# A two-layer graph network: units written out instead of looped, and the splitting of weights at the start and between the layers rebuilt

### What does this kernel compute?

```python
h = jnp.maximum(_layernorm(x, axis=-1), 0.0)
for l in range(L):                                     # L = 2
    m_left = jnp.einsum('bsh,oh->bso', h, W_left[l])
    m_right = jnp.einsum('bsh,oh->bso', h, W_right[l])
    u_left = jnp.einsum('bih,bjh->bij', h, m_left) / temper
    u_right = jnp.einsum('bih,bjh->bij', h, m_right) / temper
    u = u_left * adj_tri + u_left * diag_mask + u_right * jnp.swapaxes(adj_tri, 1, 2)
    delta_exp_u = jnp.exp(u) * adj
    attention = delta_exp_u / (jnp.sum(delta_exp_u, axis=2, keepdims=True) + 1e-10)
    h_lin = jnp.einsum('bsh,oh->bso', h, W_lin[l]) + b_lin[l]
    ctx = jnp.matmul(attention, h_lin)
    h = jax.nn.relu(_layer_norm(ctx, ln_a[l], ln_b[l]))
return x + h
```

### What does the change do?

Every engine's program is written out for all 32 units. The landing places for weights are seven instead of three (four more lie in the operand buffers of odd units, which are free at the start); in the exchange three are used. A chunk is split in four instructions per engine instead of seven. The host lays out weights and adjacency so that each load is contiguous. In the opening VectorE makes the low halves in place of GpSimd, GpSimd does its setup before the weight sums, and TensorE waits for that setup only ahead of its first use. The ScalarE read `u4` of the last third of a unit moves ahead of the two activations of the next rows.

```diff
-WEIGHT = {1: 0, 2: 1, 6: 2, 7: 3, 5: 4, 3: 5, 4: 6}
-SPLIT = (0, 1, 5, 4, 3, 2, 6)
+WEIGHT = {1: 0, 2: 1, 7: 2, 6: 3, 5: 4, 4: 5, 3: 6}
+STEPS = (slice(0, 2), slice(6, 7), slice(4, 6), slice(2, 4))
...
+        hop_flat = hops[1][:].rearrange("p o k r -> p (o k r)").bitcast(F32)
+        raw = ([raw_of(res[:].rearrange("p a h -> p (a h)")),
+                raw_of(v_hi[:].rearrange("p a h -> p (a h)").bitcast(F32)),
+                raw_of(v_lo[:].rearrange("p a h -> p (a h)").bitcast(F32))]
+               + [raw_of(hop_flat[:, 2 * H * i:2 * H * (i + 1)]) for i in range(4)])
+        W_SLOT = (0, 1, 2, 3, 4, 5, 6, 0, 1) + (0, 1, 2, 0, 0, 0, 0, 1, 2)
...
-        def all_units(eng, unit):
-            half = (NGROUP - 4) // 2
-            unit(0, 0, 0)
-            unit(1, 0, 1)
-            with eng.Fori(0, half) as i:
-                unit(2 * i + 2, 0, 0)
-                unit(2 * i + 3, 0, 1)
...
+        def all_units(unit):
+            for n in range(UNITS):
+                unit(n, n // NGROUP, n % 2)
...
-            if is_unit(n, 0):
-                return {0: (2, 0), 1: (2, 1), 2: (3, 0), 3: (3, 1), 5: (4, 0), 6: (4, 1), 8: (5, 0), 9: (5, 1),
-                        11: (6, 0), 12: (6, 1), 13: (7, 0), 14: (7, 1), 16: (8, 0), 17: (8, 1)}.get(slot)
...
+        CHUNKS = {
+            0: {0: (2, 0), 1: (2, 1), 3: (3, 0), 5: (3, 1), 7: (4, 0), 9: (4, 1), 11: (5, 0), 13: (5, 1),
+                14: (6, 0), 15: (6, 1), 16: (7, 0), 17: (7, 1), 18: (8, 0), 19: (8, 1)},
+            NGROUP - 1: {13: (9, 0), 14: (9, 1), 16: (10, 0), 17: (10, 1), 18: (11, 0), 19: (11, 1),
+                         22: (12, 0), 25: (12, 1), 33: (13, 0), 34: (13, 1)},
+            NGROUP: {5: (14, 0), 6: (14, 1), 11: (15, 0), 12: (15, 1), 16: (16, 0), 17: (16, 1),
+                     18: (17, 0), 19: (17, 1)}}
...
@@ load_chunk (SyncE) @@
-                if c < WCH:
-                    wait(sp, s_w_lo, 7 * (c - 2))
...
+                if W_BEFORE[c] >= 0:
+                    sp.wait_ge(s_w_lo, 4 * W_BEFORE[c] + 4)
                 for s in range(2):
...
+                    sp.dma_start(raw[W_SLOT[c]][:, s], w_chunks[c, :, s]).then_inc(s_w_in[W_SLOT[c]], 16)
...
@@ load_adj (SyncE) @@
-                sp.dma_start(mask[0:S, :, :], adjt[bass.ds(g * GG, GG), :, :].rearrange("g j i -> j g i")
-                             ).then_inc(s_adj_in, 16)
-                sp.dma_start(mask[S:P, :, :], adj[bass.ds(g * GG, GG), :, :].rearrange("g j i -> j g i")
-                             ).then_inc(s_adj_in, 16)
+                sp.dma_start(mask[:], adj_rows[g]).then_inc(s_adj_in, 16)
...
@@ unit (SyncE), unit 15 ("ends") and unit 16 ("begins") @@
+                if ends:
+                    load_chunk(9)
...
-                if ends:
-                    sp.wait_ge(s_p[4], 5 * n + 1)
-                    load_chunk(WCH)
...
-                if ends:
-                    load_chunk(WCH + 1)
+                if ends or begins:
+
+                    sp.wait_ge(s_av, 4 * n)
+                    load_chunk(10 if ends else 16)
+                    load_chunk(11 if ends else 17)
...
@@ opening (GpSimd): setup, then only sums @@
-            for i in (A11, A12):
-                for r in range(2):
-                    h_lo(r, i)
...
+            weight_sums(0, 0)
+            weight_sums(1, 0)
+            for i in (S1, S3, S2, S4):
+                for r in range(2):
+                    pool.wait_ge(s_lo, {S1: 8, S3: 6}.get(i, 0) or 8)
+                    h_sum(r, i)
...
@@ unit (ScalarE) @@
                 m_high(n, par, 2, 11)
+                chunk(19)
+                u4(n, par, 2)
                 if prep:
                     relu(r + 1, 0, nl)
                     relu(r + 1, 1, nl)
-                u4(n, par, 2)
                 m_high(n, par, 2, 22)
...
@@ weight_lo and the opening (VectorE) @@
+                for step in (2 * half, 2 * half + 1):
+                    dve.wait_ge(s_w_hi, 4 * c + step + 1)
+                    nc.vector.scalar_tensor_tensor(chunk_home(c, step, (w_lo, wv_lo)), chunk_step(c, step), W_SCALE,
+                                                   chunk_home(c, step, (w_hi, wv_hi)), ALU.mult, ALU.subtract
                                                    ).then_inc(s_w_lo, 1)
...
+            for r in range(2):
+                first_lo(r, A11)
+            weight_lo(0, 0)
+            weight_lo(1, 0)
+            for i in (A12, A21, A22):
+                for r in range(2):
+                    first_lo(r, i)
+            weight_lo(0, 1)
+            weight_lo(1, 1)
+            for i in (S2, S3, S1, S4):
+                for r in range(2):
+                    first_lo(r, i)
...
@@ m_p1, sums and the opening (TensorE) @@
                 if is_unit(n, 0):
-                    pe.wait_ge(s_w_lo, 14 * (i + 1))
+                    pe.wait_ge(s_w_lo, 8 * (i + 1))
...
             def sums(n):
+                if n == 0:
+                    pe.wait_ge(s_setup, 8)
...
-            pe.wait_ge(s_setup, 8)
             pe.wait_ge(s_clear, 2)
```

More of the change, by code:

```diff
@@ L39, in wait, with build @@
     eng.wait_ge(sem, count)
-def build(nc, x, adj, adjt, wt, b_lin, ln_a, ln_b, out):
-    GRAPHS, S, _ = adj.shape
+def build(nc, x, adj_rows, adj_pairs, w_chunks, b_lin, ln_a, ln_b, out):
+    NGROUP, _, GG, S = adj_rows.shape
     H = x.shape[1]
@@ L49, in build @@
     ROWS = PAIRS * P
-    GG = 2 * PAIRS
-    NGROUP = GRAPHS // GG
     UNITS = 2 * NGROUP
@@ L70, in build @@
         wv_lo = sb("wv_lo", [P, 7, HK, HALF], F16)
-        hop = [[sb(f"hop{i}_{o}", [P, K, 2 * P], F16) for o in range(8)] for i in range(2)]
+        hops = [sb(f"hop{i}", [P, 8, K, 2 * P], F16) for i in range(2)]
+        hop = [[hops[i][:, o] for o in range(8)] for i in range(2)]
         v_hi = sb("v_hi", [P, PAIRS, H], F16)
@@ L107, in raw_of @@
             return t.rearrange("p (s k c) -> p s k c", s=2, k=K)
-        raw = [raw_of(res[:].rearrange("p a h -> p (a h)")),
-               raw_of(v_hi[:].rearrange("p a h -> p (a h)").bitcast(F32)),
-               raw_of(v_lo[:].rearrange("p a h -> p (a h)").bitcast(F32))]
+        hop_flat = hops[1][:].rearrange("p o k r -> p (o k r)").bitcast(F32)
[4 more added lines that the diff above has]
+        W_SLOT = (0, 1, 2, 3, 4, 5, 6, 0, 1) + (0, 1, 2, 0, 0, 0, 0, 1, 2)
+        W_TURN = [W_SLOT[:c + 1].count(W_SLOT[c]) for c in range(2 * WCH)]
+        W_BEFORE = [max([b for b in range(c) if W_SLOT[b] == W_SLOT[c]], default=-1) for c in range(2 * WCH)]
         mask_flat = mask[:].rearrange("p g r -> p (g r)")
@@ L197, in build @@
         s_out = [sem(f"rows_stored{t}") for t in range(2)]
-        s_w_in = [sem(f"w_in{t}") for t in range(3)]
+        s_w_in = [sem(f"w_in{t}") for t in range(7)]
         s_blin = sem("blin_in")
         s_ab = sem("ab_in")
-        def all_units(eng, unit):
-            half = (NGROUP - 4) // 2
-            unit(0, 0, 0)
-            unit(1, 0, 1)
-            with eng.Fori(0, half) as i:
-                unit(2 * i + 2, 0, 0)
-                unit(2 * i + 3, 0, 1)
[L211 to L219, removed]
+        def all_units(unit):
+            for n in range(UNITS):
+                unit(n, n // NGROUP, n % 2)
         def is_unit(n, which):
-            return isinstance(n, int) and n == which
+            return n == which
         def has_before(n):
@@ L234, in before_layer @@
             return 0 if is_unit(n, NGROUP) else layer
-        def chunk_at(n, slot):
-            if is_unit(n, 0):
-                return {0: (2, 0), 1: (2, 1), 2: (3, 0), 3: (3, 1), 5: (4, 0), 6: (4, 1), 8: (5, 0), 9: (5, 1),
-                        11: (6, 0), 12: (6, 1), 13: (7, 0), 14: (7, 1), 16: (8, 0), 17: (8, 1)}.get(slot)
[L241 to L256, removed]
-            c %= WCH
[L258 to L266, removed]
+        CHUNKS = {
[5 more added lines that the diff above has]
+                     18: (17, 0), 19: (17, 1)}}
@@ new lines, in chunk_at, with chunk_home, chunk_step @@
+        def chunk_at(n, slot):
+            return CHUNKS.get(n, {}).get(slot)
+        def chunk_home(c, step, which):
+            c %= WCH
+            t = which[0] if c < K else which[1]
+            at = slice(c * P, (c + 1) * P) if c < K else slice((c - K) * P, (c - K + 1) * P)
+            return t[:, STEPS[step], :, at].rearrange("p a k c -> p (a k) c")
+        def chunk_step(c, step):
+            r = raw[W_SLOT[c]]
+            return (r[:, 0], r[:, 1, HK:K, :], r[:, 0], r[:, 1])[step]
@@ L274, in pair_rows @@
         def pair_rows(r):
-            return z if isinstance(r, int) and r == 1 else xr
+            return z if r == 1 else xr
         def piece_count(r, i):
-            if isinstance(r, int) and r < 2:
+            if r < 2:
                 return 2 * i + r + 1
@@ L352, in transpose @@
                 sp.sem_inc(s_carrier, 1)
-                buf, j = (0, r) if isinstance(r, int) and r < 2 else (place["buf"], place["pair"])
```

(182 more changed lines are left out.)

17 lines of the change are left out of this document (2 added, 15 removed).

### What did one profiled run look like?

The page is one execution under the profiler, slowest core; times in us unless marked ns, Lnnn a source line. Parts: engine busy times, 40 slices in busy tenths (PEclk is TensorE's granted clock), DMA queues, the critical chain, the costliest instruction groups (busy, mean ns, idle before and its releaser), DMA issues.

```text
span 2571.5 us, 57379 instructions
## 1 busy us (share of the span) xinstructions
PE 2310.5 (90%) x21568; PEld 1809.0 (70%) x21568; DVE 1826.3 (71%) x3328; ACT 948.8 (37%) x1791; POOL 1042.9 (41%) x1076
## 2 busy tenths in 40 slices
PE   1699999999999999999757999999999999999996
PEld 1577777777777777777635777777777777777774
DVE  4777777777676677777666777677777767777776
ACT  3533334333333333333433333334333333333331
POOL 6643344334344334334544444344334424433420
PEclk9899999999999999999978999999999999999998
DMA  7334343443344333334434444444544444554521
GB/s 172 86 72 89 94 100 87 96 90 78 80 104 96 85 94 73 88 95 99 108 78 117 115 112 108 113 112 115 120 119 99 119 99 112 119 117 118 127 78 56
DMA packets 536247, 259.56 MB, mean 101 GB/s; under 512 B 466592, under 2 KB 494240, under 8 KB 535968
## 3 DMA queue, kind: packets, MB, share of 16 engines
q1 hardware_dynamic: 535968, 255.69, 42.1%
HBM read 104.60 MB, written 50.33 MB: 60 GB/s over the span
## 4 chain that ended last, share of the span: by engine, by line
PE 38%; issue 28%; POOL 15%; DVE 13%; DMA 3%; ACT 2%; SPq 1%; POOLq 0%; DVEq 0%; ACTq 0%
POOL ring L531 7%; PE ps_a L1295 4%; PE ps_a L1299 4%; PE ps_a L1297 4%; PE ps_a L1309 3%; PE ps_a L1311 2%; PE ps_a L1313 2%; DVE m_lo L969 2%; PE ps_b L1299 2%; PE ps_b L1297 2%; PE ps_b L1295 2%; DMA res<-w_t 2%; DVE c_bn L1075 1%; POOL xr L537 1%; PE ps_s L1406 1%
## 5 line engine op out<-in xcount | busy, mean ns | idle before, releaser
L531 POOL TENSOR_TENSOR ring<-xr,ring 128x384 f16<-128x384 f32 x500 | 489.6, 991 | 685.5 <-ACT ring L711 684.9
L1295 PE MATMUL ps_a<-hop,w_hi 128*128 128x256 f16 x2304 | 639.1, 277 | 128.9 <-POOL block_ones L660 51.0
L1297 PE MATMUL ps_a<-hop,w_hi 128*128 128x256 f16 x2304 | 638.8, 277 | 0.0
L1299 PE MATMUL ps_a<-hop,w_lo 128*128 128x256 f16 x2304 | 638.6, 277 | 0.0
L1295 PEld LDWEIGHTS ps_a<-hop,w_hi 128*128 128x128 f16 x2304 | 229.0, 99 | 183.4 <-POOL block_ones L660 51.0
L752 ACT ACTIVATE m_hi<-stage 128x512 f16<-128x512 f32 x288 | 181.3, 630 | 459.0 <-DVE stage L960 260.5
L969 DVE TENSOR_TENSOR m_lo<-stage,m_hi 128x512 f16<-128x512 f32 x288 | 251.1, 872 | 129.5 <-ACT m_hi L752 129.4
L1297 PE MATMUL ps_b<-hop,w_hi 128*128 128x256 f16 x1152 | 314.0, 273 | 0.0
L1299 PE MATMUL ps_b<-hop,w_lo 128*128 128x256 f16 x1152 | 314.0, 273 | 0.0
L1295 PE MATMUL ps_b<-hop,w_hi 128*128 128x256 f16 x1152 | 314.0, 273 | 0.0
L1309 PE MATMUL ps_a<-wv_hi,hop 128*128 128x384 f16 x768 | 254.6, 331 | 34.0 <-DVE stage L998 26.8
(11 more groups left out here) (159 smaller groups left out, 5216.0 us busy)
## 6 DMA issues: line engine op xcount, KB each, us to landing
h_rows<-z SPq DMA_DIRECT2D x64, 384.0 KB, 2.8
xr<-h_rows SPq DMA_DIRECT2D x64, 384.0 KB, 3.8
res<-x_rows SPq DMA_DIRECT2D x64, 384.0 KB, 3.8
out<-z SPq DMA_DIRECT2D x64, 384.0 KB, 4.2
xr<-x_rows SPq DMA_DIRECT2D x62, 384.0 KB, 4.1
res<-w_t SPq DMA_DIRECT2D x24, 384.0 KB, 4.6
hop<-ring SPq DMA_TRANSPOSE x505, 2.8
mask<-adj_t SPq DMA_DIRECT2D x32, 128.0 KB, 2.7
```

Source lines behind the costliest of these rows:

```text
L531: nc.gpsimd.tensor_tensor(to[:, 1, :], piece_at(pair_rows(r), i), to[:, 0, :], ALU.subtract).then_inc(s_lo, 1)
L1295: nc.tensor.matmul(to, w_hi[:, w, k, at], h[:, k, :], start=(fresh and oo == 0 and k == 0), stop=False, skip_group_check=True)
L1297: nc.tensor.matmul(to, w_hi[:, w, k, at], h[:, HK + k, :], start=False, stop=False, skip_group_check=True)
L1299: ins = nc.tensor.matmul(to, w_lo[:, w, k, at], h[:, k, :], start=False, stop=(k == HK - 1), skip_group_check=True)
```

### What were the times without the change?

| | before |
|---|---|
| time, median of 3 runs | 2580.09 us (2579.67 to 2580.4) |
| profiled execution: its time / its span | 2573.21 / 2571.5 us |
| granted TensorE clock, mean share of full speed | 0.974 |
| TensorE busy (PE) | 2310.5 us, 90% |
| VectorE (DVE) | 1826.3 us, 71% |
| GpSimd (POOL) | 1042.9 us, 41% |
| ScalarE (ACT) | 948.8 us, 37% |
| instructions executed | 57379 |
| instruction fetch by DMA (q8, q14) | 3.18 and 0.70 MB, 0.5% and 0.1% of 16 engines |

### Did it help?

The kernel now needs 3.2% less time.

| | before | after |
|---|---|---|
| time, median | 2579.88 us | 2497.97 us (2494.94 to 2498.95) |
| ratio | | 0.9684, 95% interval 0.9668 to 0.9699 |
| span of the profiled execution | 2571.5 us | 2497.2 us |
| TensorE busy | 2310.5 us | 2300.2 us |
| granted TensorE clock, mean share | 0.974 | 0.975 |

What follows compares the result with a forecast made beforehand. TensorE was taken to bound the middle, weight preparation on ScalarE, VectorE and GpSimd both ends of layer 0. Gains of 60 + 28 + 27 = 115 us gave 2465 us, range 2435 to 2500.

Steps and rivals of the forecast that it cites:

- steady units: Written-out units without loop edges, and the moved read: 64 us together, counted as 60 because the pushed-back relu may return a little.
- opening: First 155 us: TensorE starts near 35 us, not 51, but soon waits for S2 and remaining chunks; 28 us gained.
- exchange of weights: Exchange, 200 us: TensorE 54 us short; early chunks overlap, four of nine share a place, splits remain; half gained, 27 us.
- The loop edges: Steady units: writing every unit out removes the edges, where TensorE waited 30.3 us for "issue", ten times.
- The read: Steady units: reading partial product 5 before two ScalarE row activations removes TensorE's 33.5 us wait for it.
- The forecast's other working of the same term: Looped units at 76.4 us against written-out neighbours at 72.8: twelve save 44 us in layer 0, layer 1 about 20.
- four larger instructions for seven: Opening: splits come as four larger instructions instead of seven, part of the 28 us; the chunks' VectorE work is hardly less.
- The way to a slower kernel: Whole written-out program: instruction starvation, 1 us fetch stall in each of some 150 stretches, about 2615 us; chance of slower 0.03.

### Why was the prediction right in its range and wrong at both ends of layer 0?

The forecast was 2465 us, with a range of 2435 to 2500, as the sum of 60 us in steady units, 28 us in the opening and 27 us in the exchange of weights. The kernel took 2498 us, 82 us less than before and not 115; it lies in the range by 2 us. Below, a unit is measured from the start of its softmax reciprocal on VectorE, its mark, to the next unit's; the steady units are all but the first, the last and the two of the exchange.

**Main cause of the gain.** 64 of the 82 us come from two small things, which act nearly all in the steady units: the loops that went, and the read that moved. The old kernel with nothing but its units written out took 2529 us (ratio 0.9815); with nothing but the ScalarE read of partial product 5 moved ahead of two activations, 2558 us (0.9929); with both, 2513 us (0.9751). The whole rebuilding of opening, exchange and loads is worth the remaining 17 us.

**Steady units: right in size (58 us by the marks, 60 forecast), wrong in parts.** The loop edges were priced at the idle time that the profile charges to "issue", 30 us. Writing out alone took 47 us from the steady units: those 30 us, 13 us of TensorE's busy time for the same matmuls, and 4.5 us of waits for the read. Three of the five edges in layer 1 cost 4.6 to 4.7 us where the wait shows 2.7 to 2.8: behind the wait the granted clock fell (0.57 in a window of 4 us behind one edge) and TensorE's matmuls started every 0.21 instead of 0.11 us for some 3 us. The two edges without that cost 3.0 and 3.2 us.

The Trainium skill, "Runtime: NRT & Kernel Launch", section "Instruction fetch mechanics", says that a taken branch to a target outside the two pages held at the time breaks the sequential prefetch, and that the engine then waits until the target's page is fetched. The trace agrees in that the ten waits, 3.0 us each on average, sit at the loop edges and vanish when the loops go; that a fetch is what ends them, no row shows.

The read was priced at 33.5 us of waiting and brought 15 us in the steady units: 21 less in layer 0, where the waits fell from 22.9 to 2.7 us, and 6 more in layer 1, where there had been none. There the new order made TensorE wait half a microsecond a unit for VectorE, which cost 0.2 us a unit, and two more loop edges were followed by the slow clock, 3.5 us together. That the error on the edges and the error on the read nearly cancelled was luck. The forecast's other working of the same term was the sounder one: looped units against neighbours already written out gave 44 us in layer 0 and about 20 in layer 1, and 42 and 16 us came.

**Opening: the step that failed.** The forecast said that TensorE would start near 35 instead of 51 us, which it did (35.0), and that 28 us would be gained by this and by VectorE's help and larger split instructions. Only 2.6 us came. Against the old kernel with both small edits the first unit ended only 1 us earlier (155.9 against 156.9 us). Two experiments size the parts. With TensorE held until 49.7 us the mark of the first unit came 6.0 us later, so a start 14.7 us earlier is worth 6 us: ScalarE first makes the operand halves, then reads the first product (at 45.8 us, without waiting for it), and only then splits the third chunk, so the splits begin 8 us earlier and not 15. And the splits themselves grew slower. With the second half of each split in four instructions, each waiting for its own GpSimd difference, the first unit ended 7.0 us earlier (149.0 us). The change had put two large instructions there, which wait for all four differences, so that a chunk's round took 9.0 us; with four instructions 7.8 us, in the old kernel 7.4 us. A round is the way of one chunk from ScalarE's first high half over GpSimd to VectorE's last low half, timed here on the third chunk; seven follow one another in unit 0. My step "four larger instructions for seven" counted instructions and VectorE work; what mattered was how early the first of them can start.

So 6.0 us won by the earlier start and 7.0 us lost to the longer rounds nearly cancel; the remaining 2 us were not sorted out. One thing in them may be the clock: up to the first mark about the same 650 matmuls kept TensorE busy for 84 us at a mean granted clock of 0.85, against 76 us at 0.90 in the old kernel with both small edits; how much of that reached the mark is not shown. That the chunks also stand at later places is not the cause: with the old places the kernel took 2500 us, the same.

**Exchange: half as large as forecast (13 us against 27).** The mechanism was right: more landing places let loads run ahead. ScalarE's waits for weight loads in the two units fell from 37.8 to 20.8 us, though a load into the first place took about as long as before (4.4 against 4.6 us from issue to landing, medians). The step that failed is that the splits were taken to remain as they were; they became longer. ScalarE's waits for GpSimd's differences rose from 21.7 to 35.9 us. With the finer splits these waits were 24.3 us and the two units of the exchange took 199.5 instead of 208.5 us, so 9 of the missing 14 us are theirs.

**The way to a slower kernel** was named as starved instruction fetch. It did not occur: fetch fell from 3.18 to 2.79 MB on its main queue, and TensorE's matmuls have no wait for "issue" left. Its price, 1 us in each of 150 stretches, came from no row.

**Open.** What holds unit 0 at about 149 us even with finer splits was not isolated, nor why the VectorE read comes later in layer 1 once the read of partial product 5 is moved. With finer splits the exchange still costs 199.5 - 145 = 54 us over two steady units of 72.5 us, and no run tells how much of that is work and how much is order.

### What carries over to other kernels?

Price a loop edge on the bottleneck engine by comparing units inside the loop with neighbours already written out, not by the wait alone, since the slower matmuls behind the wait are busy time in the profile. When several engines pass a piece of data to and fro, merging instructions lengthens the round if the merged one must wait for the last of its inputs: look at what the first small instruction waited for before merging it with the next. An earlier start is worth only what the next engine in the chain can use of it; follow its program order to the first instruction that really moves.

### What did the runs show of the hardware?

At seven of the ten loop edges a stop of TensorE of 2.4 to 3.7 us was followed, 0.3 to 1.4 us after matmuls had resumed, by some 3 us in which 256-column matmuls started every 0.21 instead of 0.11 us. Behind the edge between units 19 and 20, a stop of 2.78 us, the granted clock was 0.57 in a window of 4 us and 1.00 in the next. At the other three edges, stops of 2.73, 2.76 and 3.54 us, it stayed at 1.00, so in this trace the length of the stop alone does not tell which edge is followed by slow matmuls; what does was not isolated. I had not expected that so short a stop costs anything beyond itself.
